# Four residual graph layers on one core: products in steps of one tile, a bias moved into the dividing pass, normalisations split between two engines, and an order that crosses batches

## The edit

Five things are done. Each four-tile value product of TensorE (`v`, `wo`, `h1`, `v2`, `v3`, `pv1`, `pv3`) becomes four steps of one tile, so that other steps can stand between them. The bias of layer 1's values is no longer added as they are copied: ScalarE copies them without it, and since the weights of a row sum to one after the division, VectorE adds the bias to the divided result. Of each normalisation VectorE does two tiles and ScalarE the other two, as scale times x plus shift, with the shift made in a small VectorE operation. The statistics of layer 1's input are split into two halves with steps of their own. And all the orders are new: the last steps of a batch in stream B (`pv3.1` to `pv3.3`, two masks, the slopes and the stores) stand among the first steps of the next batch. Parts of the long lists are left out.

```diff
 ORDER = {
     "PE": """
-        A.v.0 A.score0.0 A.score0.1 A.qk.2 A.qk.3 A.score0.2 A.score0.3 B.turn_norm.0 A.turn.0 A.score0.4 A.turn.1
-        B.sums2.0 A.score0.5 B.v2.0 B.factors.0 A.turn.2 A.score0.6 A.turn.3 A.score0.7 A.pv0.0 A.turn.4 A.score0.8
-        A.turn.5 A.score0.9 A.turn.6 A.score0.10 A.turn.7 A.score0.11 A.turn.8 A.score0.12 A.pv0.1 A.turn.9
...
-        B.pv2.12 B.pv2.13 B.pv2.14 B.pv2.15 A.turn_norm.1 B.out2.1 A.h1.0 A.proj1.0 A.proj1.1 A.score1.0 A.score1.1
-        A.score1.2 A.turn.32 B.turn_norm.1 A.score1.3 A.turn.33 B.v3.0 A.turn_norm_next.0 A.turn.34 B.sums3.0
-        A.qk_next.0 A.qk_next.1 A.turn.35 B.masks_next.0 B.masks_next.1 A.pv1.0 B.masks_next.2 B.masks_next.3
-        B.pv3.0
+        A.v.0 B.pv3.1< A.v.1 A.v.2 A.v.3 B.masks_next.2< B.pv3.2< A.score0.0 A.score0.1 A.qk.2 B.masks_next.3<
+        A.qk.3 A.score0.2 A.score0.3 B.pv3.3< A.turn.0 A.score0.4 A.turn.1 A.score0.5 A.turn.2 A.score0.6 A.turn.3
+        A.score0.7 A.pv0.0 A.turn.4 A.score0.8 A.turn.5 B.turn_norm.0 A.score0.9 A.turn.6 A.score0.10 B.sums2.0
+        B.v2.0 A.turn.7 A.score0.11 B.v2.1 A.turn.8 A.score0.12 B.factors.0 A.turn.9 B.v2.2 B.v2.3 A.score0.13
+        A.turn.10 A.score0.14 A.pv0.1 A.turn.11 A.score0.15 A.turn.12 A.score0.16 A.turn.13 A.score0.17 A.pv0.2
+        A.turn.14 A.score0.18 A.turn.15 A.score0.19 A.turn.16 A.score0.20 A.turn.17 A.score0.21 A.pv0.3 B.pv2.0
...
+        B.pv2.9 A.turn.28 A.turn.29 A.turn.30 A.turn.31 A.out0.1 A.pv0.6 A.pv0.7 B.pv2.10 B.pv2.11 A.wo.0 A.wo.1
+        A.wo.2 A.wo.3 B.pv2.12 B.pv2.13 B.pv2.14 B.pv2.15 A.turn_norm.1 B.out2.1 A.h1.0 A.h1.1 A.h1.2 A.h1.3
+        A.proj1.0 A.proj1.1 A.score1.0 A.score1.1 A.score1.2 A.turn.32 B.turn_norm.1 A.score1.3 A.turn.33 B.v3.0
+        B.v3.1 B.v3.2 A.turn_norm_next.0 A.turn.34 B.v3.3 A.qk_next.0 A.qk_next.1 A.turn.35 B.sums3.0 A.pv1.0
+        A.pv1.1 B.masks_next.0 A.pv1.2 B.masks_next.1 A.pv1.3 B.pv3.0
     """,
     "DVE": """
-        B.stats.0 A.score0.0 A.score0.1 B.norm.0 A.qk.2 A.score0.2 A.qk.3 A.score0.3 B.turn_norm.0 A.score0.4
-        A.score0.5 B.sums2.0 B.factors.0 A.score0.6 A.score0.7 A.score0.8 A.score0.9 A.score0.10 B.weights2.0
...
-        B.weights2.26 B.weights2.27 A.halve0.1 B.weights2.28 B.weights2.29 B.weights2.30 B.weights2.31 A.wo.0
-        A.stats.1 B.out2.0 A.norm.1 A.turn_norm.1 B.out2.1 A.h1.0 B.elu2.0 A.proj1.0 A.proj1.1 B.stats.1 A.score1.0
-        A.score1.1 B.norm.1 A.stats_next.0 B.turn_norm.1 A.score1.2 A.score1.3 A.norm_next.0 B.edge_sums3.0
-        B.edge_sums3.1 A.turn_norm_next.0 B.edge_sums3.2 B.edge_sums3.3 B.edges3.0 A.qk_next.0 A.qk_next.1
-        B.edges3.1 B.edges3.2 B.edges3.3 B.masks_next.0 B.masks_next.1 B.values3.0 B.values3.1 B.values3.2
-        B.values3.3 A.pv1.0 B.masks_next.2 B.masks_next.3 A.elu1.0 B.slope.0 B.slope.1 B.store.0 B.store.1
+        A.score0.0 A.score0.1 A.qk.2 B.masks_next.3< B.slope.0< A.score0.2 A.qk.3 A.score0.3 B.slope.1< B.store.0<
+        A.score0.4 B.store.1< A.score0.5 B.stats.0 A.score0.6 A.score0.7 B.norm.0 A.score0.8 B.turn_norm.0
+        A.score0.9 B.sums2.0 A.score0.10 A.score0.11 A.score0.12 B.factors.0 A.score0.13 A.score0.14 A.score0.15
+        A.score0.16 B.weights2.0 B.weights2.1 A.den0.0 A.score0.17 A.score0.18 B.weights2.2 A.score0.19 B.weights2.3
...
+        A.den0.1 B.out2.0 B.weights2.23 B.weights2.24 B.weights2.25 B.weights2.26 B.weights2.27 A.halve0.1
+        B.weights2.28 B.weights2.29 B.weights2.30 B.weights2.31 A.wo.0 A.wo.1 A.half_stats.0 A.half_stats.1
+        A.stats.1 A.norm.1 A.turn_norm.1 B.out2.1 B.elu2.0 B.stats.1 A.proj1.0 A.proj1.1 B.norm.1 A.score1.0
+        A.score1.1 A.stats_next.0 A.score1.2 B.turn_norm.1 A.score1.3 A.norm_next.0 A.turn_norm_next.0 A.qk_next.0
+        B.edge_sums3.0 B.edge_sums3.1 B.edge_sums3.2 B.edge_sums3.3 A.qk_next.1 B.edges3.0 B.edges3.1 B.edges3.2
+        B.edges3.3 B.values3.0 B.values3.1 B.values3.2 B.values3.3 A.pv1.0 B.masks_next.0 A.elu1.0 B.masks_next.1
+        B.masks_next.2
     """,
     "ACT": """
-        A.v.0 A.exp.0 A.qk.2 A.qk.3 A.exp.1 A.exp.2 B.turn_norm.0 A.turn.0 A.exp.3 A.turn.1 A.exp.4 B.factors.0
-        A.turn.2 A.turn.3 A.exp.5 A.exp.6 A.exp.7 A.turn.4 A.turn.5 A.exp.8 A.turn.6 A.turn.7 A.exp.9 A.turn.8
...
-        A.turn.28 A.turn.29 A.turn.30 A.turn.31 A.out0.1 A.halve0.1 B.copy2.1 A.turn_norm.1 B.elu2.0 A.proj1.0
-        A.proj1.1 A.exp.32 A.exp.33 A.turn.32 B.turn_norm.1 A.exp.34 A.turn.33 A.exp.35 B.v3.0 A.turn_norm_next.0
-        A.turn.34 B.edge_sums3.0 B.edge_sums3.1 B.edge_sums3.2 A.qk_next.0 B.edge_sums3.3 A.qk_next.1 A.turn.35
-        B.edges3.0 B.edges3.1 B.edges3.2 B.edges3.3 A.elu1.0
+        A.v.0 A.exp.0 A.qk.2 A.exp.1 A.qk.3 A.exp.2 A.turn.0 A.exp.3 A.turn.1 A.turn.2 A.turn.3 A.exp.4 A.exp.5
+        A.exp.6 B.norm.0 A.turn.4 A.turn.5 B.turn_norm.0 A.turn.6 A.exp.7 A.exp.8 A.exp.9 A.turn.7 B.factors.0
+        A.turn.8 A.exp.10 A.turn.9 A.exp.11 A.turn.10 A.exp.12 A.exp.13 A.turn.11 A.turn.12 A.exp.14 A.exp.15
...
+        A.exp.31 A.turn.28 A.turn.29 A.turn.30 A.turn.31 A.out0.1 A.halve0.1 A.norm.1 B.copy2.1 A.turn_norm.1
+        B.elu2.0 A.h1.0 A.h1.1 A.proj1.0 A.proj1.1 A.exp.32 B.norm.1 A.exp.33 A.turn.32 B.turn_norm.1 A.exp.34
+        A.turn.33 A.exp.35 A.norm_next.0 A.turn_norm_next.0 A.turn.34 B.v3.0 A.qk_next.0 A.qk_next.1 A.turn.35
+        B.edge_sums3.0 B.edge_sums3.1 B.edge_sums3.2 B.edges3.0 B.edge_sums3.3 B.edges3.1 B.edges3.2 B.edges3.3
...
     """,
     "POOL": """
-        B.stats.0 A.qk.2 A.qk.3 A.out0.0 A.out0.1 B.elu2.0 A.stats.1 A.edges_next.0 B.stats.1 A.stats_next.0
-        A.qk_next.0 A.qk_next.1 B.store.0 A.edges_next.1 B.store.1
+        A.qk.2 A.qk.3 B.store.0< B.store.1< B.stats.0 A.out0.0 A.out0.1 B.elu2.0 A.stats.1 B.stats.1 A.stats_next.0
+        A.edges_next.0 A.edges_next.1 A.qk_next.0 A.qk_next.1
     """,
     "SP": """
-        A.qk.2 B.spread.0 B.spread.1 B.spread.2 B.spread.3 A.qk.3 B.spread.4 B.spread.5 B.spread.6 B.spread.7
+        A.qk.2 A.qk.3 B.spread.0 B.spread.1 B.spread.2 B.spread.3 B.spread.4 B.spread.5 B.spread.6 B.spread.7
         A.load_next.0 A.qk_next.0 A.qk_next.1
...
+            def values(S, b, k, t, wh, wl, psum):
+
+                if t == 0 and psum is not wo_psum:
                     lo_of(S, b, k)(0)
-                for t in range(NT):
-                    mm = three(S.pair[:, t * D:(t + 1) * D], cols(S.hT_hi, S.hT_lo, t * P, (t + 1) * P),
-                               cols(wh, wl, 0, D), "lhs", hi_of(S, b, k) if t == 0 else None,
-                               lo_of(S, b, k) if t == 0 else None)
-                    if t % (NT // 2) == NT // 2 - 1:
-                        mm.then_inc(psum.sem, 1)
...
             def turn_norm_a(b, s, k):
                 pe.wait_ge(A.normed.sem, A.normed.at(b, k + 1))
+                pe.wait_ge(A.normed_rest.sem, A.normed_rest.at(b, k + 1))
...
+            def v(b, s, t):
+                if t == 0 and later(b, 1):
                     pe.wait_ge(y1_ok.sem, y1_ok.at(b - 1, 2))
-                else:
+                elif t == 0:
                     pe.wait_ge(qk_lo_ok.sem, qk_lo_ok.at(b, 2))
-                values(A, b, 1, w_hi["Wv"], w_lo["Wv"], A.v_psum)
+                values(A, b, 1, t, w_hi["Wv"], w_lo["Wv"], A.v_psum)
...
+            def rows_product(S, i, weights, value, psum):
+
+                for j in range(NT):
+                    mm = pe.matmul(S.pair[:, i * D:(i + 1) * D], weights(i, j),
+                                   value[:, j, :], start=j == 0, stop=j == NT - 1)
+                if i % (NT // 2) == NT // 2 - 1:
+                    mm.then_inc(psum.sem, 1)
+
+            def pv1(b, s, i):
+                if i == 0:
+                    pe.wait_ge(kept.sem, kept.at(b, BLOCKS))
+                    if b == BATCH - 1:
+                        pe.wait_ge(masked.sem, masked.at(b, BLOCKS))
+                    else:
+                        pe.wait_ge(qk_lo_ok.sem, qk_lo_ok.at(b + 1, 2))
+                rows_product(A, i, lambda i, j: A.probsT[:, i, j * P:(j + 1) * P], A.val, o1_psum)
...
+            def pv3(b, s, i):
+                if i == 0:
+                    pe.wait_ge(att3.sem, att3.at(b, NT))
+                    pe.wait_ge(val3_ok.sem, val3_ok.at(b, NT))
+                rows_product(B, i, lambda i, j: B.probsT[:, j, i * P:(i + 1) * P], B.val, o3_psum)
...
+            def normalise(S, b, k, x):
+                act.wait_ge(S.shifted.sem, S.shifted.at(b, k + 1))
+                for t in range(NT // 2, NT):
+                    last = act.activation(S.xn[:, t, :], x[:, t, :], ACT.Identity, scale=S.rstd[:, t:t + 1],
+                                          bias=S.shift[:, t - NT // 2:t - NT // 2 + 1])
+                last.then_inc(S.normed_rest.sem, 1)
...
+            def h1(b, s, half):
+                act.wait_ge(h1_psum.sem, h1_psum.at(b, half + 1))
+                act.activation(A.val[:, 2 * half:2 * half + 2, :].rearrange("p t d -> p (t d)"),
```

(42 more changed lines are left out.)

## The computation

```python
h = relu(layernorm(x)); x = x + L0(h)   # 8 heads of 32: softmax(mask(q k^T / sqrt(32))) v, relu, @ Wo
h = relu(layernorm(x)); x = x + L1(h)   # g = h W^T + b; elu(softmax(mask((g attn) g^T)) g)
h = relu(layernorm(x)); x = x + L2(h)   # 8 heads: softmax(mask(leaky_relu(s_i + s_j))) (h W), elu
h = relu(layernorm(x)); x = x + L3(h)   # Wh = h W; softmax over i of mask(leaky(s_i + s_j)); leaky(att @ Wh)
```

## Where the time went without the edit

| | |
|---|---|
| median of three runs | 1931.08 us |
| time of the profiled execution | 1931.1 us |
| its span in the trace | 1929.3 us |
| TensorE busy | 1720.0 us, 89% |
| VectorE busy | 1538.4 us, 80% |
| ScalarE busy | 1091.3 us, 57% |
| GpSimd busy | 309.9 us, 16% |
| start of the transposes of layer 1's normalised tiles, two batches in a row | 903.41 and 1014.31 us |
| granted TensorE clock, mean | 0.975 of full speed |

### Its profile

How to read it: one execution, slowest core, us unless ns; L and a number is a source line. 1 busy time by engine, 2 the same in 40 slices (tenths; PEclk the granted TensorE clock), 3 DMA queues, 4 the chain that set the end, 5 groups by cost and what they waited for, 6 DMA issues and landing times.

```text
span 1929.3 us, 38227 instructions
## 1 busy us (share of the span) xinstructions
PE 1720.0 (89%) x14304; PEld 1269.6 (66%) x14304; DVE 1538.4 (80%) x3751; ACT 1091.3 (57%) x2387; POOL 309.9 (16%) x445
## 2 busy tenths in 40 slices
PE   2678999999999999999999999999999999999854
PEld 2466676766768676676857677685767667676723
DVE  4355888888888888888898888888888888888764
ACT  0555658475665748565574846556484656658302
POOL 0202120211212011121202121121212112120000
PEclk8899999999999999999999999999999999999977
DMA  3304122231413223141322313141232314122010
GB/s 90 88 34 106 60 68 76 68 108 34 121 56 81 63 77 100 39 116 56 88 67 74 93 54 102 56 111 56 67 88 63 93 56 117 60 70 75 1 56 11
DMA packets 86518, 139.75 MB, mean 72 GB/s; under 512 B 20288, under 2 KB 30656, under 8 KB 86336
## 3 DMA queue, kind: packets, MB, share of 16 engines
q1 hardware_dynamic: 75584, 112.13, 20.7%
q0 software_dynamic: 10752, 25.18, 4.5%
HBM read 61.47 MB, written 8.65 MB: 36 GB/s over the span
## 4 chain that ended last, share of the span: by engine, by line
PE 62%; DVE 20%; ACT 11%; issue 2%; SPq 1%; DMA 1%; POOL 1%; DVEq 0%; ACTq 0%
PE A_ring L608 11%; PE B_bank L732 8%; PE A_ring L588 6%; PE A_ring L672 6%; PE B_pair L672 6%; PE A_sums L626 5%; ACT probs L798 4%; PE A_ring L467 3%; DVE B_probsT L1105 3%; PE A_ring L473 3%; PE A_ring L468 3%; ACT A_probsT L805 3%; DVE probs L979 2%; ACT B_probsT L854 2%; PE B_pair L517 2%
## 5 line engine op out<-in xcount | busy, mean ns | idle before, releaser
L798 ACT ACTIVATE probs<-probs,neg_max 128x512 f32<-128x512 f32 x576 | 412.1, 719 | 126.3 <-DVE neg_max L979 126.3
L979 DVE CUSTOM_DVE_ANT_0 probs<-A_ring,mask 128x512 f32<-128x512 f32 x576 | 386.0, 687 | 91.6 <-PE A_ring L588 87.9
L805 ACT ACTIVATE A_probsT<-A_ring 128x512 f32<-128x512 f32 x576 | 335.4, 595 | 69.9 <-PE A_ring L608 64.0
L1105 DVE SCALAR_TENSOR_TENSOR B_probsT<-r_all,gf,adjT 128x512 f32<-128x512 f32 x512 | 365.7, 756 | 9.5 <-DMA r_all<-r_rows 7.4
L608 PE MATMUL A_ring<-ident,probs 128*128 128x128 f32 x2304 | 349.0, 276 | 11.6 <-DVE neg_max L979 7.5
L608 PEld LDWEIGHTS A_ring<-ident,probs 128*128 128x128 f32 x2304 | 265.9, 141 | 123.9 <-ACT probs L798 53.5
L588 PE MATMUL A_ring<-k_stack,q_stack 128*128 128x512 f32 x512 | 242.5, 480 | 44.4 <-DMA k_stack<-qk_hi 12.1
L588 PEld LDWEIGHTS A_ring<-k_stack,q_stack 128*128 128x128 f32 x512 | 95.8, 190 | 126.7 <-issue 62.6
L732 PE MATMUL B_bank<-B_probsT,B_val 128*32 128x512 f32 x1024 | 137.8, 611 | 13.8 <-DVE B_probsT L1105 13.6
L626 PE MATMUL A_sums<-A_probsT,A_val 128*32 128x128 f32 x4096 | 135.0, 275 | 2.5 <-ACT A_probsT L805 2.5
L732 PE MATMUL B_bank<-B_probsT,gf 128*32 128x512 f32 x1024 | 136.3, 604 | 0.0
(11 more groups left out here) (192 smaller groups left out, 3295.6 us busy)
## 6 DMA issues: line engine op xcount, KB each, us to landing
r_all<-r_rows SPq DMA_DIRECT2D x128, 256.0 KB, 3.8
adj_in<-in_adj SPq DMA_DIRECT2D x32, 512.0 KB, 4.4
q_stack<-qk_hi SPq DMA_DIRECT2D x256, 64.0 KB, 2.5
k_stack<-qk_hi SPq DMA_DIRECT2D x256, 64.0 KB, 2.0
x_in<-in_x SPq DMA_DIRECT2D x16, 512.0 KB, 4.1
q_stack<-qk_lo POOLq DMA_DIRECT2D x128, 64.0 KB, 2.3
k_stack<-qk_lo POOLq DMA_DIRECT2D x128, 64.0 KB, 2.4
q_stack<-qk_lo SPq DMA_DIRECT2D x128, 64.0 KB, 2.0
```

What stands on the lines that cost most here:

```text
L798: act.activation(probs[:, k % RING, :], probs[:, k % RING, :], ACT.Exp, scale=-1.0, bias=neg_max[:, k:k + 1], accum_out=den[:, k:k + 1]).t ...
L805: act.activation(A.probsT[:, slot, :], bank, ACT.Copy).then_inc(kept.sem, 1)
L979: dve.tensor_tensor_reduce(out=probs[:, k % RING, :], in0=bank, in1=mask[s][:, t, :], scale=1.0, scalar=3e38, op0=ALU.add, op1=ALU.min, ac ...
L1105: last = dve.scalar_tensor_tensor(out=B.probsT[:, u % 2 * G + g, :], in0=r_all[:, g, :], scalar=gf[:, j, h:h + 1], in1=adjT[:, j, :], op0= ...
```

## Expected

TensorE bounds the steady part, so only about 6 us idle per batch and pipeline fill and drain can be won: -0.3 + 1.0 + 0.7 + 0.6 + 0.4 = 2.4 us per batch, 38 in all, cut to 28: 1903 us (1878 to 1931).

## Measured

New time over old: 1.0026, so close to no change.

The changed kernel takes 1933.32 us (median of 12 runs, 1930.84 to 1939.52) against 1929.26 us for the kernel before in the same session: a ratio of 1.0026, 95% interval 1.0014 to 1.0038 (the two medians alone give 1.0021). It is slower by 0.2 to 0.3%, where 1903 us had been forecast. The profiled execution took 1939.5 us, the longest of the twelve, some 6 us above the median; its span is 1937.7 us. Its granted TensorE clock, 0.970 over the run, is the median of the twelve.

A forecast was written before the change was run, and what follows sets the result against it.

The forecast's parts named there:

- half of the normalisation ahead of layer 1's turn on ScalarE: Ahead of layer 1's turn VectorE normalises four tiles in 1.39 us; half goes to ScalarE, 0.7 us less per batch.
- out2.0 out of the wait: Eight transposes back of layer three, taking 0.98 us, no longer fill TensorE's wait for layer 1's normalised tile.
- bias off VectorE's queue: The bias pass (0.69 us) leaves VectorE's queue ahead of the ELU and k_stack passes; 1.0 us per batch should go.
- steps across batches: Masks and last-layer products in the next batch cover the value copy, 0.7 us; sums3 before the value product covers qk_lo, 0.6.
- VectorE's relief: VectorE sheds about 3.2 us per batch, 0.3 given back in the divide, shortening other small waits by 0.4 us.
- discount for new waits: A quarter taken off the 38 us sum for new waits behind ScalarE, whose queue runs in order, leaving 28 us.
- The wait for the normalised tile: At layer 1's turn, ScalarE's half saves 0.7 us, the moved transposes cost 0.98: net 0.3 us lost per batch.
- The strongest way to the other side: ScalarE's half or value copy behind exponentials stalls TensorE 1.5 us more at two places per batch: 1951 us; slower, 0.10.

## Looking back

### Why the prediction was wrong

The forecast was 1903 us (1878 to 1931), faster with a chance of 0.77; 1933.3 us was measured. The change is a sum of four parts, two that win and two that lose. One of them is named often below: out2.0, the first eight transposes back of the third layer, which the change moves to an earlier place. Walking from the kernel before to the changed one a part at a time:

| step | us | difference |
|---|---|---|
| kernel before | 1928.4 | |
| + bias in the divide, ScalarE copies layer 1's values (with steps of one tile, statistics in halves) | 1923.7 | -4.7 |
| + new order, but with out2.0 left in the wait | 1917.6 | -6.0 |
| + half of each normalisation on ScalarE | 1924.1 | +6.4 |
| + out2.0 moved out of the wait (the full change) | 1933.3 | +9.2 |

Each difference is known to some 2 to 3.5 us. The first two steps were measured on one path only; the last two, taken in the other order, are 10.0 for out2.0 and 5.7 for the halves.

**The kernel became slower instead of faster because two parts lose more (15.6 us) than the other two win (10.7). The main one is the move of out2.0 out of TensorE's wait for layer 1's normalised tiles.** With these transposes put back alone the changed kernel took 1924.1 instead of 1933.3 us. Without this part the change would have been a gain of 0.23%; with it, the gain of the others is lost.

That is the cause of the outcome, but not of the size of the miss. Against the terms of the prediction's sum, in us over 16 batches:

| term | forecast | measured |
|---|---|---|
| half of the normalisation ahead of layer 1's turn on ScalarE | 11 won | 6.4 lost (all normalisations) |
| out2.0 out of the wait | 16 lost | 9.2 lost |
| bias off VectorE's queue | 16 won | 4.7 won, at most |
| steps across batches, in the new order | 21 won | 6.0 won |
| VectorE's relief | 6 won | not apart from the others |
| discount for new waits | 10 lost | not apart from the others |

**The step that failed in its mechanism is the half of the normalisation given to ScalarE: priced as a gain, it is a loss. The bias and the new order are mis-sized gains. The move of out2.0 had been priced higher than it cost.**

- **The wait for the normalised tile, "0.3 us lost per batch".** The prediction saw that eight transposes leave the wait and netted 0.98 us lost against 0.7 won. The 0.7 us was never won, see the next point, and the wait grew from 1.49 to 2.18 us. The loss had the right direction, but two errors in its size worked against each other. At their new place the transposes fill another wait, for the copied blocks: TensorE waits 13.9 us more at the turn, but 2.0 instead of 9.9 us there. And the step left out what follows the longer wait: TensorE's granted clock fell to 0.50 for about 3.4 us behind it in 10 of 14 batches of the profiled execution, where behind 1.49 us it never fell. With eight transposes whose result nobody reads put into the wait, the changed kernel took 1926.9 us: some 6.4 of the 9.2 us are the clock, and the rest is what the waits cost together. The Trainium skill, in "TensorE: Matmul & The Clock Gate", Part 1, has an idle TensorE run at half its 2.4 GHz; the 0.50 seen here, 1.2 GHz, agrees with that.

- **Half of the normalisation on ScalarE, "0.7 us less".** This step failed: it took VectorE's saving for the whole and gave ScalarE's half no time of its own. ScalarE takes 1.09 us for two tiles, behind a shift of 0.17 us on VectorE, 1.26 us in all, against 1.39 us for all four tiles on VectorE. With all tiles on VectorE in the changed kernel the wait at layer 1's turn was 2.19 instead of 2.17 us, so the split wins 0.02 us there. One 128x256 tile takes 592 ns on ScalarE, 407 ns on VectorE. The Trainium skill, in "ScalarE: Activation LUTs", section "What ACT_TABLE_LOAD costs", gives 186 ns plus 0.833 ns per element, plus about 93 ns for each per-partition scale or bias operand; an estimate by that page is 186 + 213 + 186 = 585 ns, and the trace's 584 to 601 ns agrees. In the normalisation of the next batch's input ScalarE's half stands behind an exponential and ends 1.1 us after VectorE's, which leaves TensorE waiting 7.1 us in 13 batches; with the halves back on VectorE that wait is gone. The halves cost 6.4 us in all (1917.6 to 1924.1 us, with out2.0 in the wait).

- **The strongest way to the other side, "ScalarE's half behind exponentials".** This rival, an extra stall of 1.5 us at two turns per batch, names the mechanism rightly. In the changed order the stall is a third of that, 0.5 us, and at one turn per batch; with the new code in the old order and the halves behind the exponentials there, TensorE stalled up to 2.9 us at three turns per batch and the kernel took 2044.4 us, against 1923.7 with all tiles on VectorE.

- **The bias off VectorE's queue, "1.0 us per batch".** Right in kind, too large: 16 us were forecast, 4.7 us measured (1923.7 against 1928.4) with this part and two small ones, the steps of one tile and the statistics in halves. The wait for k_stack fell from 15.5 to 2.9 us between 240 and 1700 us, but the third scores of the layer then waited 9.5 instead of 2.9 us for masks: a part of the wait had only moved behind. TensorE's idle time in that stretch fell from 80.5 to 69.5 us, more than the kernel won, as its busy time over the whole run rose from 1720.0 to 1724.7 us for the same 14304 matmuls; why it rose stays open.

- **Steps across batches, "0.7 + 0.6 us per batch".** The waits named did go or shrink: that for the copied values from 10.9 us to none, that for qk_lo from 10.6 to 6.3. But the slope passes of the last layer and the statistics of stream B's next input now stand between VectorE's masks of the first blocks, and the transposes of the blocks wait 26.1 us for masks instead of 7.5. The sum left that out. That it comes from the order is shown by two kernels that differ in the order alone, with all normalisation on VectorE: 25.8 us in the new order, 6.7 in the old one. TensorE's idle in 1460 us of the steady part is 81.4 us in the new order and 69.5 in the old one (both with all tiles on VectorE, out2.0 in the wait). That the new order is still 6.0 us faster must then come from TensorE's busy time: over the whole run it is 1705.8 against 1724.7 us for the same 14304 matmuls. The prediction had said that only idle time could be won. What shortened it was not isolated; the traces point to the third layer's products of weights and values (pv2), which stand in 7 runs per batch instead of 11. Standing alone between blocks such a product of eight records takes 1.00 us to the next instruction, and it starts some 0.17 us later behind a transpose than a score does; within a run the next one follows after 0.86 to 0.88 us.

- **VectorE's relief, "0.4 us per batch".** VectorE shed 62 us, 3.9 per batch where 3.2 were forecast, but more than half of it bought nothing: with all normalisation back on VectorE it works 35 us more (1511.6 against 1476.4) and the kernel is 5.7 us faster. A relief of an engine counts only at the waits that it ends. What the relief itself is worth, no run shows.

- **The discount of a quarter**, 10 us, was meant for new waits behind ScalarE. The new waits behind VectorE's masks and the clock weren't in it, and the range ended 2 us below the median.

### What to carry to other kernels

Before an instruction is moved out of a wait, price three things: what the wait grows by, what the instruction fills at its new place, and whether the granted clock behind the wait falls; if it does, even useless work in the wait can pay (6.4 us here). To split a pass between two engines, add the hand-over and the other engine's own time per tile, and look at what stands ahead of it in that engine's queue: the later half sets the end. Add up a reordering from all of its new waits, not just from those that it removes, and run its parts apart, since winning and losing parts can hide each other.

### What the runs showed of the hardware that had not been expected

- An idle of 2.17 to 2.19 us on a busy TensorE was followed by a granted clock of 0.50 in 10 of 14 batches of one kernel (17.1 us of missing clock) and in 7 of 14, every second batch, in the one with all normalisation on VectorE (11.9 us), while behind idles of 1.16 to 1.50 us it never fell in the steady part of five kernels. In the kernel before with out2.0 moved, idles of 2.34 to 2.35 us brought it down in 5 of 14 batches. The same wait thus does not always cost the same.
- Missing clock is not lost time. In the kernel with all normalisation on VectorE a batch with a fall took 0.77 us longer than one without (111.31 and 110.54 us, 7 batches each), and in the changed kernel 0.74 us (111.95 and 111.21), though 1.71 us of clock is missing in each fall. So 17.1 us of missing clock in the changed kernel's trace stand against 6.4 us that its median fell by with the unread transposes in the wait. Its profiled execution was the longest of twelve, but not for its clock, whose 0.970 is the median of the twelve. Where the other half goes was not isolated; in the changed kernel the later wait for k_stack is 7.8 us, and 10.8 us with the unread transposes, when the clock doesn't fall.
